# VectorE alternates additions and block sums by half image; one TensorE step joins the front layers of an image with the last layer of the image before

**Trace summary.** One profiled execution on the slowest core, in us unless ns is written; L12 is line 12 of the kernel. 1 busy time (PEld: TensorE's weight loads), 2 busy tenths in 40 slices (PEclk: granted clock), 3 DMA queues, 4 the chain that ended last, 5 costly groups with the idle time before them and its releaser, 6 DMA issues.

```text
span 1493.3 us, 17419 instructions
## 1 busy us (share of the span) xinstructions
PE 1095.7 (73%) x4224; PEld 740.5 (50%) x4224; DVE 1207.7 (81%) x706; ACT 909.6 (61%) x1665; POOL 778.4 (52%) x1540
## 2 busy tenths in 40 slices
PE   2777778777778777677777777776777777777776
PEld 2545545445455455455454454554554554545543
DVE  5587888887887978887888878888888788788886
ACT  4675566565665665665656656656657556566562
POOL 1555555455555555455554555554555545555553
PEclk9887787787787877877877878878778778788787
DMA  9789999898999999998989999999989899999948
GB/s 360 317 338 370 357 384 359 351 394 351 369 365 375 372 377 358 386 352 366 387 345 378 362 373 367 380 357 380 371 352 391 339 381 366 373 368 379 359 196 338
DMA packets 38635, 539.20 MB, mean 361 GB/s; under 512 B 4454, under 2 KB 5734, under 8 KB 5734
## 3 DMA queue, kind: packets, MB, share of 16 engines
q1 hardware_dynamic: 38622, 539.05, 90.2%
HBM read 270.60 MB, written 268.44 MB: 361 GB/s over the span
## 4 chain that ended last, share of the span: by engine, by line
PE 40%; DVE 27%; POOL 13%; issue 11%; ACT 6%; DMA 1%; SPq 1%; POOLq 1%; ACTq 0%; DVEq 0%
DVE block_sum L237 24%; PE small_ps L312 15%; PE up_ps L353 10%; PE l_ps L338 8%; PE l_ps L329 5%; POOL h L570 4%; ACT junk L425 3%; POOL st L553 3%; DVE img L253 2%; POOL rest L601 2%; PE small_ps L298 2%; POOL norm L555 2%; PE small_ps L295 1%; DMA img<-x_dram 1%; POOL st L543 1%
## 5 line engine op out<-in xcount | busy, mean ns | idle before, releaser
L253 DVE SCALAR_TENSOR_TENSOR img<-img,bias_sb,up_ps 128x1024 f32<-128x1024 f32 x512 | 638.7, 1278 | 257.8 <-PE up_ps L353 254.2
L237 DVE TENSOR_REDUCE block_sum<-img 128x64 f32<-128x4096 f32 x128 | 559.6, 4412 | 17.9 <-DMA img<-x_dram 17.9
L425 ACT ACTIVATE junk<-img,shift 128x2048 bf16<-128x2048 f32 x256 | 511.5, 1998 | 15.6 <-ACT shift L415 4.5
L329 PE MATMUL l_ps<-h,w_sb 128*128 128x288 f32 x1024 | 314.1, 455 | 214.8 <-ACT h L463 141.6
L353 PE MATMUL up_ps<-up_sb,stack 120*128 120x512 bf16 x1024 | 388.1, 479 | 41.0 <-DVE img L253 39.6
L329 PEld LDWEIGHTS l_ps<-h,w_sb 128*128 128x128 f32 x1024 | 200.0, 205 | 300.3 <-ACT h L463 172.5
L582 POOL TENSOR_TENSOR h<-h 128x256 f32<-128x256 f32 (+2 forms) x384 | 192.7, 502 | 286.3 <-ACT h L463 266.2
L570 POOL TENSOR_TENSOR h<-neigh,centre 128x192 f32<-128x192 f32 x384 | 206.6, 573 | 175.5 <-ACT neigh L446 175.5
L312 PEld LDWEIGHTS small_ps<-norm,w_sb 128*128 128x128 f32 x1024 | 234.8, 326 | 101.5 <-POOL norm L555 79.1
L312 PE MATMUL small_ps<-norm,w_sb 128*128 128x64 f32 x1024 | 237.8, 414 | 32.0 <-POOL norm L555 31.8
L445 ACT COPY centre<-small_ps 128x128 f32<-128x128 f32 x64 | 17.0, 266 | 283.3 <-PE small_ps L312 283.3
(11 more groups left out here) (25 smaller groups left out, 552.5 us busy)
## 6 DMA issues: line engine op xcount, KB each, us to landing
img<-x_dram SPq DMA_DIRECT2D x128, 2048.0 KB, 12.6
out_dram<-img SPq DMA_DIRECT2D x128, 2048.0 KB, 7.3
up_sb<-up_w_dram SPq DMA_DIRECT2D x1, 960.0 KB, 11.1
w_sb<-w_dram SPq DMA_DIRECT2D x1, 512.0 KB, 13.2
w_sb<-w_dram SPq DMA_DIRECT2D x2, 256.0 KB, 13.4
group_sb<-group_w_dram SPq DMA_DIRECT2D x1, 128.0 KB, 2.2
bias_sb<-biases_dram SPq DMA_DIRECT2D x1, 3.0 KB, 13.0
part_sb<-part_w_dram SPq DMA_DIRECT2D x1, 0.9 KB, 8.6
```

The costliest lines, as they stand in the source:

```text
L237: nc.vector.tensor_reduce(block_sum[:, slot(c), t, :].rearrange("p (a b) -> p a b", a=GRID), img[:, slot(c), t, :].rearrange("p (a r b s) ...
L253: nc.vector.scalar_tensor_tensor(out=pix, in0=pix, scalar=b3_sb[:, t:t + 1], in1=up_ps[:, q % 2, :], op0=ALU.add, op1=ALU.add).then_inc(ad ...
L329: mm = nc.tensor.matmul(l2_ps[:, n, 0:QN], w2_sb[:, k, m * P:(m + 1) * P], h1[:, k, n * QN:(n + 1) * QN], start=(k == 0), stop=(k == HT - 1))
L425: nc.scalar.activation(junk[:], img[:, slot(c), t, part * SQ:(part + 1) * SQ], ACT.Square, bias=shift64[:, slot(c), t:t + 1], scale=-64.0, ...
```

**Starting point.**

| quantity | before |
|---|---|
| time, median of 3 | 1507.33 us |
| span of the profiled execution | 1493.3 us |
| PE busy | 1095.7 us, 73% |
| DVE (VectorE) busy | 1207.7 us, 81% |
| ACT (ScalarE) busy | 909.6 us, 61% |
| POOL (GpSimd) busy | 778.4 us, 52% |
| DMA | 539.20 MB, 361 GB/s, queue 90.2% busy |
| additions, DVE L253, 512 of them | mean 1278 ns; idle before them 257.8 us, of it 254.2 for PE L353 |
| block sums, DVE L237, 128 of them | mean 4412 ns; idle before them 17.9 us |
| last layer, PE L338, 128 products in 512 records | 176.1 us busy |
| chain that ended last | PE 40%, DVE 27%, POOL 13%, issue 11%, ACT 6% |

**Computes.**

```python
x = x + conv_ref(group_norm(x), w1, b1, w2, b2, w3, b3)   # x: 64 x 256 x 64 x 64, float32; 32 groups

def conv_ref(features, w1, b1, w2, b2, w3, b3):
    fs = features.reshape(B, 256, 8, 8, 8, 8).mean(axis=(3, 5))          # 8 x 8 grid of block means
    pad = jnp.pad(fs, ((0, 0), (0, 0), (1, 1), (1, 1)))
    nb = the 9 shifted views of pad; center = fs                          # per grid position
    pairs = jnp.concatenate([center, nb], axis=-1)                        # B, 64, 9, 512
    h = relu(pairs @ w1 + b1)                                             # first layer
    h = relu(h @ w2 + b2)                                                 # second layer
    agg = (h @ w3 + b3).mean(axis=2)                                      # last layer, mean of the 9
    return jax.image.resize(agg, (B, 256, 64, 64), method='bilinear')
```

**Change tried.**

`steps` now runs from step -1 to step B + 1, and each engine's step has a new order. VectorE adds the second half of image c - 2, sums the blocks of half 0 of image c + 1, adds the first half of image c - 1, and sums the blocks of half 1. TensorE does the moments of c and the last layer of c - 1 with chunks 6 and 7 of c - 2, then the first layer of c around chunk 0 of c - 1, then all four products of the second layer of c between chunks of c - 1. GpSimd begins with the second fold of c - 1 and has the split parts ahead of the pair sums. ScalarE reads the last layer's result right after the moments and does all four second-layer ReLUs in one step. SyncE's stores and loads follow the order of the additions.

```diff
+        FIRST, LAST = -1, B + 1
+        FULL = 2
+
         def num(c):
             return c[0] * RING + c[1] if c[0] is not None else c[1]
 
@@ -153,23 +156,24 @@
             passes = c[1] // RING + 1
             return 16 * (c[0] + passes) if c[0] is not None else 16 * passes
 
-        def steps(eng, step, head=2, tail=2):
-
-            for k in range(head):
-                step((None, k), k, None)
-            with eng.Fori(0, (B - head - tail) // RING) as r:
+        def exists(c, d=0):
+
+            return c[0] is not None or 0 <= c[1] + d < B
+
+        def later(c):
+
+            return c[0] is not None or c[1] > 0
+
+        def steps(eng, step, ahead):
+
+            rounds = (B - ahead - FULL) // RING
+            for k in range(FIRST, FULL):
+                step((None, k))
+            with eng.Fori(0, rounds) as r:
                 for k in range(RING):
-                    step((r, head + k), None, None)
-            for k in range(B - tail, B):
-                step((None, k), None, B - 1 - k)
-
-        def early(first, d):
-
-            return first is not None and first < d
-
-        def late(last, d):
-
-            return last is not None and last < d
+                    step((r, FULL + k))
+            for k in range(FULL + rounds * RING, LAST + 1):
+                step((None, k))
...
+            def step(c):
+                old, new = shifted(c, -2), shifted(c, RING - 2)
+                refill = exists(c, -2) and exists(c, RING - 2)
+                if exists(c, -2):
+                    store(old, 1)
+                if refill:
+                    reload(new, 0)
+                if exists(c, -1):
+                    store(shifted(c, -1), 0)
+                if refill:
+                    reload(new, 1)
+
+            steps(sp, step, RING - 2)
...
-            pool_blocks((None, 0), 0)
-            pool_blocks((None, 0), 1)
-            channel_sums((None, 0))
-            dve.wait_ge(weights_in, 16 * WEIGHT_DMAS)
-
-            def step(c, first, last):
-                if not early(first, 2):
-                    add(shifted(c, -2), 0)
+
+            def step(c):
+                if c[0] is None and c[1] == 1:
+                    dve.wait_ge(weights_in, 16 * WEIGHT_DMAS)
+                if exists(c, -2):
                     add(shifted(c, -2), 1)
-                if not late(last, 1):
+                if exists(c, 1):
                     pool_blocks(shifted(c, 1), 0)
+                if exists(c, -1):
+                    add(shifted(c, -1), 0)
+                if exists(c, 1):
                     pool_blocks(shifted(c, 1), 1)
                     channel_sums(shifted(c, 1))
 
-            steps(dve, step)
-            for k in (B - 2, B - 1):
-                for t in range(CT):
-                    add((None, k), t)
+            steps(dve, step, 1)
...
-            shift((None, 0), 0)
-            shift((None, 0), 1)
-
-            def step(c, first, last):
-
-                ups = [] if early(first, 2) else list(range(2, CH))
-
-                def chunks(n):
-                    for _ in range(min(n, len(ups))):
-                        upsample(shifted(c, -2), ups.pop(0))
-
-                prev = shifted(c, -1)
-                if first == 2:
-
-                    chunks(4)
-                if not early(first, 1):
-                    second_layer(prev, 2)
-                    second_layer(prev, 3)
-                group_moments(c)
-                if not late(last, 1):
-                    shift(shifted(c, 1), 0)
-                if first != 2:
-                    chunks(2)
-                first_layer(c, 0)
-                chunks(1)
-                first_layer(c, 1)
-                chunks(1)
-                for half in range(HALVES):
-                    if not early(first, 1):
-                        last_layer(prev, half)
-                    chunks(1)
-                if not late(last, 1):
-                    shift(shifted(c, 1), 1)
-                second_layer(c, 0)
-                second_layer(c, 1)
-                if not early(first, 1):
+
+            def step(c):
+                nxt, prev, old = shifted(c, 1), shifted(c, -1), shifted(c, -2)
+                if exists(c):
+                    group_moments(c)
+                if exists(c, -1):
+                    last_layer(prev, 0)
+                if exists(c, -2):
+                    upsample(old, 6)
+                if exists(c, -1):
+                    last_layer(prev, 1)
+                if exists(c, -2):
+                    upsample(old, 7)
+                if exists(c, 1):
+                    shift(nxt, 0)
+                if exists(c):
+                    first_layer(c, 0)
+                if exists(c, -1):
                     upsample(prev, 0)
+                if exists(c):
+                    first_layer(c, 1)
+                if exists(c, -1):
                     upsample(prev, 1)
-
-            steps(pe, step, head=3, tail=1)
-            second_layer((None, B - 1), 2)
-            second_layer((None, B - 1), 3)
-
-            for n in range(2, CH):
-                if n >= CH - HALVES:
-                    last_layer((None, B - 1), n - (CH - HALVES))
-                upsample((None, B - 2), n)
-            for n in range(CH):
-                upsample((None, B - 1), n)
+                if exists(c, 1):
+                    shift(nxt, 1)
+                if exists(c, -1):
+                    upsample(prev, 2)
+                for q in range(4):
+                    if exists(c):
+                        second_layer(c, q)
+                    if exists(c, -1) and q < 3:
+                        upsample(prev, 3 + q)
+
+            steps(pe, step, 1)
...
-            def step(c, first, last):
+            def step(c):
                 nxt, prev = shifted(c, 1), shifted(c, -1)
-                more = not late(last, 1)
-                if not early(first, 1):
-                    relu2(prev, 2)
-                    relu2(prev, 3)
-                read_moments(c)
-                if more:
+                if exists(c):
+                    read_moments(c)
+                if exists(c, -1):
+                    read_agg(prev, 0)
+                    read_agg(prev, 1)
+                if exists(c, 1):
                     read_shift(nxt, 0)
                     squares(nxt, 0, 0)
-                read_first_layer(c)
-                for half in range(HALVES):
-                    if not early(first, 1):
-                        read_agg(prev, half)
-                    relu1(c, half)
-                if not early(first, 1):
+                if exists(c, -1):
                     middle_part(prev, 0)
                     middle_part(prev, 1)
-                if more:
+                if exists(c, 1):
                     squares(nxt, 0, 1)
+                if exists(c):
+                    read_first_layer(c)
+                    relu1(c, 0)
+                    relu1(c, 1)
+                if exists(c, 1):
                     read_shift(nxt, 1)
                     squares(nxt, 1, 0)
-                relu2(c, 0)
-                relu2(c, 1)
-                if more:
+                if exists(c):
+                    relu2(c, 0)
+                    relu2(c, 1)
+                if exists(c, 1):
                     squares(nxt, 1, 1)
-
-            steps(act, step)
-            relu2((None, B - 1), 2)
-            relu2((None, B - 1), 3)
-            for half in range(HALVES):
-                read_agg((None, B - 1), half)
-                middle_part((None, B - 1), half)
+                if exists(c):
+                    relu2(c, 2)
+                    relu2(c, 3)
+
+            steps(act, step, 1)
...
-            def step(c, first, last):
+            def step(c):
                 prev = shifted(c, -1)
-                statistics(c)
-                if not early(first, 1):
+                if exists(c, -1):
                     fold(prev, 1)
-                pair_sums(c)
-                if not early(first, 1):
+                if exists(c):
+                    statistics(c)
+                if exists(c, -1):
                     for half in range(HALVES):
                         rest_part(prev, half)
                     for half in range(HALVES):
                         stack_parts(prev, half)
-                fold(c, 0)
-
-            steps(pool, step)
-            fold((None, B - 1), 1)
-            for half in range(HALVES):
-                rest_part((None, B - 1), half)
-                stack_parts((None, B - 1), half)
+                if exists(c):
+                    pair_sums(c)
+                    fold(c, 0)
+
+            steps(pool, step, 1)
```

More of the change, by code:

```diff
@@ L55, in conv_preact_program @@
     PADG = GRID + 2
-    assert CT == 2 and HT == 2 and B > RING and (B - 4) % RING == 0 and NCH == 4
+    assert CT == 2 and HT == 2 and B > 2 * RING and NCH == 4
     x_v = x.rearrange("b (t p) h w -> (b t) p (h w)", p=P)
@@ L209, in reload @@
                 load(c, t)
```

(29 more changed lines are left out.)

**Forecast.** It took a one-step loop through chunk 0 to bound the kernel: 18.4 + 7.1 + 0.6 us, stated as 26 us, then took 25.4 us an image, 1507 + 64 x 2.6 = 1673 us. Predicted 1670 us, range 1600 to 1725.

**Outcome.** The kernel now needs 15.6% more time.

The changed kernel took 1741.77 us (median of 4 runs, 1737.38 to 1742.58) against 1507.15 us before (the median with a fourth run, of 1496.99 us): a ratio of 1.1563, 95% interval 1.1522 to 1.1603. It is slower by 234.6 us, 3.67 us for each of the 64 images.

What follows compares the result with a forecast made beforehand.

Steps and rivals of the forecast that it cites:

- nothing closed into a loop before: Kernel before: the way from an image's first layer to its first upsampled chunk exceeds a step, but nothing closes it into a loop.
- chunk 0 between the two parts of the first layer closes one: TensorE: chunk 0 of the previous image needs that image's whole tail, so a full image's chain becomes a one-step loop.
- the loop's terms: From an image's last ReLU to the next's: 18.4 us through the first-layer ReLU, then TensorE 7.1 and last ReLU 0.6.
- Chunk 0 and the first layer's second part: TensorE terms of the loop: chunk 0 about 0.8 us, the first layer's second part 1.9 us.
- four second-layer products and three chunks: TensorE term near the loop's end: products of 1.2 us and chunks of 0.76 us, 7.1 us together.
- The other terms: Fold 2.5, last layer 1.6, TensorE 3.3, squares 2.1, middle 0.6, stack 0.7, read-out 0.7, pair sums 3.3, ReLUs 0.9 and 0.6.
- I take 25.4 us an image: The pace forecast for the whole changed kernel, 2.6 us an image more than before, giving 1673 us.
- VectorE's waits hide beside the loop: VectorE: its waiting, 257.8 us in all before, runs beside the loop.
- DMA gets slack: DMA queue: 90% busy before the change, it would have slack after it.
- ScalarE's order alone: ScalarE: its fixed order of two squares and four ReLUs by itself gives 24.6 us an image.

**Why the prediction was right in direction and too low in time.**

Main cause: the joint TensorE step turns the work on one image into a loop that must close once an image, through the last ReLU, the second fold, the last layer, the split into parts, chunk 0, the first layer of the next image, its pair sums, ReLU and second layer. It closes in 26.47 us an image where the kernel before took 22.8 us; 3.67 us times 64 is the loss of 234.6 us. That the pace is set there is shown by two tests of the same kind: 0.69 us of extra GpSimd work an image in that loop (44.3 us in all) cost 47.2 us (55 by the ratios to the kernel before of each session), while an extra reduction of 1.21 us an image on VectorE (77.6 us in all), with TensorE the busiest engine, cost nothing that can be measured (1736.9 us against 1741.8).

The larger part of the loop's price is TensorE's clock. In the new order TensorE waits in long pieces between bursts, its granted clock over the steady part falls from 0.80 to 0.71, and the median record of a chunk (two make a chunk) takes 634 ns where it took 381. With unused products in those waits the same order took 1557.2 us, 184.5 us less, with a clock of 0.84 and the median at 381 ns again. As many unused products a step in the kernel before changed nothing (ratio 1.0007), so it isn't the products as such. That run does not show that the kernel before has nothing to gain from the clock: there the clock rose by only 0.02, and the first layer, chunks and last layer, which stand in its chain, ran as slowly as without them. So about four fifths of the loss (184.5 of 234.6 us) went when TensorE's waits were filled and its clock rose, and the rest, a ratio of 1.037, stayed. As 0.84 is above the 0.80 of the kernel before, the fall of the clock itself may be worth somewhat less. The two are not separate causes: the loop makes the waits, bursts after them run at the lower clock, and that lengthens the loop. More waiting doesn't lower the clock every time: with the extra GpSimd work it stayed at 0.71. The Trainium skill, "TensorE: Matmul & The Clock Gate", section "HAM oscillation — how this bites in real kernels", describes waits (for DMA, in its example) between bursts of products that make the next burst start at the lower clock. This case's trace agrees at one wait: from 814 to 816 us TensorE had 0.09 us of products, and from 817 us the last layer ran at a clock of 0.50. At another it differs: after TensorE's wait of 2.85 us for the split parts, which ended at 825.6 us, the burst ran at 1.00 until 827 us.

Point by point:

- The prediction said that nothing closed into a loop before, and that chunk 0 between the two parts of the first layer closes one. The second half is right: with that chunk alone moved behind the first layer the kernel took 1658.3 us, 83.5 less (70 by the ratios). That nothing closes in the kernel before was not tested. Chunk 0 isn't the only edge: 1658.3 is still 10.9% over the kernel before.
- It summed the loop's terms to 26 us. One step in the trace took 25.94 us from fold to fold, the mean was 26.47. But the sum was right partly because its errors cancelled. Chunk 0 and the first layer's second part were put at 2.7 us and took 1.5 up to the read-out in that step; four second-layer products and three chunks were put at 7.1 us and took 8.2 (831.84 to 840.03). The other terms agree with that step to about 0.2 us each.
- **The step that failed** is the one after the sum: "I take 25.4 us an image". No row stood behind taking 0.7 us off the 26.1 us of the terms. 26.1 us would have given 1507 + 64 x 3.3 = 1718 us, inside the stated range; 25.4 gave 1673, and the range's upper end of 1725 was 17 us short of 1741.8. The remaining 24 us are what mis-sized terms leave after they partly cancel: TensorE's products were costed at the mean of the kernel before, 1.23 us for a second-layer product (314.1 us in 256) and 0.76 for a chunk (388.1 in 512). After the change they took 1.64 (420.9 in 256) and 0.91 (466.3 in 512), while half a first layer, put at 1.9 us, took 1.4 (182.9 in 128). The prediction had no term for a clock that changes with the waits.
- It said that VectorE's waits hide beside the loop. Right: its idle time ahead of additions doubled, from 257.8 to 506.7 us, and adding work there cost nothing. The alternation of additions and block sums is no culprit: with it alone undone in the new order, the kernel took 1787.8 us, 46 us more.
- It said that DMA gets slack. Right: its queue was busy 90.2% of the time before and 78.9% after.
- It said that ScalarE's order alone, with two squares and four ReLUs in the loop, would allow 24.6 us. With chunk 0 moved, one step took 24.53 us from last ReLU to last ReLU (801.42 to 825.95 us), and the mean was 25.35 (71 halves in 900 us). That fits ScalarE's squares as the next holder of the loop there, but no run tested it alone.

Open: what the last 3.7% with the unused products is made of. VectorE's block sums are back in that chain (19.2%), so VectorE and the loop probably share it; this was not isolated. Nor was the kernel before run at a much higher clock, or with more work in its fold.

**What to carry to other kernels.**

When work on several images is put into one step of engines that each go in a fixed order, look for a path from an image's last operation in one step to the next image's last operation in the next, and add it up: its length is a floor for the step, however idle every engine is. Then cost TensorE's share of it at either level of its clock, not at the mean of the old kernel, and don't take anything off the sum that no row takes off. An idle busiest engine is no proof that it sets the pace: add a little work to it and a little to a suspect in the loop, and compare. Read a long stretch of "issue" in the chain by what the other engines did in it.

**What the runs showed of the hardware.**

- More work made the changed kernel faster: 951 recorded unused products (115.2 + 73.1 + 41.1 us busy) took 184.5 us off, as the granted clock of the whole run went from 0.713 to 0.842.
- Unused products don't help by themselves. As many a step in the kernel before moved its clock from 0.80 to 0.82 in the steady part and its time by a ratio of 1.0007; they made the second layer faster (314.1 to 284.4 us), which was 4.8% of the chain, and not the first layer (237.8 to 233.3), which was 15.4%.
- The clock changes level inside the steps looked at: 0.50 from 800 us on, over the first layer; 1.00 from 812 to 816 us, half of it in the wait for the moments' input; 0.50 again at 817. There the wait isn't paid for where it stands, but by the products that come after it. After the wait that ended at 825.6 us they still ran at 1.00 until 827.
